# Mixture-of-experts blocks: the last three down-projections of a block issued between the next block's up-projections

**Trace summary.** One profiled execution on the slowest core, in us unless ns is written; L12 is line 12 of the kernel. 1 busy time (PEld: TensorE's weight loads), 2 busy tenths in 40 slices (PEclk: granted clock), 3 DMA queues, 4 the chain that ended last, 5 costly groups with the idle time before them and its releaser, 6 DMA issues.

```text
span 2133.4 us, 38294 instructions
## 1 busy us (share of the span) xinstructions
PE 1849.9 (87%) x12142; PEld 1468.3 (69%) x12142; DVE 1607.8 (75%) x3685; ACT 1309.1 (61%) x3728; POOL 1216.4 (57%) x1299
## 2 busy tenths in 40 slices
PE   5888899889998999999999999999841999999980
PEld 3666676666666766766666667667641999999980
DVE  6888878887887688788878877787651777777756
ACT  3556555655556676777777777777611676666650
POOL 5534533533354877777677767676207555555645
PEclk9999999999999999999999999999955999999995
DMA  5001100110001100000000000000005555555523
GB/s 217 25 25 30 46 25 26 35 41 25 25 26 41 35 26 26 26 26 25 26 26 26 26 26 26 26 26 11 11 18 212 179 207 206 195 191 189 190 82 112
DMA packets 83269, 147.38 MB, mean 69 GB/s; under 512 B 4656, under 2 KB 60464, under 8 KB 82736
## 3 DMA queue, kind: packets, MB, share of 16 engines
q1 hardware_dynamic: 80048, 137.14, 18.7%
q0 software_dynamic: 3072, 8.39, 1.2%
HBM read 127.16 MB, written 18.35 MB: 68 GB/s over the span
## 4 chain that ended last, share of the span: by engine, by line
PE 55%; DVE 20%; ACT 9%; POOL 8%; issue 8%; DMA 0%; ACTq 0%; POOLq 0%; DVEq 0%
PE bank L791 6%; PE bank L776 5%; PE bank L766 5%; PE bank L881 4%; PE bank L883 4%; PE bank L882 4%; DVE negmax L1159 4%; DVE probs L1171 4%; PE bank L786 3%; PE bank L806 3%; PE bank L762 3%; PE bank L808 3%; PE bank L807 3%; ACT probs L985 2%; DVE times_sin L1146 2%
## 5 line engine op out<-in xcount | busy, mean ns | idle before, releaser
L985 ACT ACTIVATE probs<-bank,negmax 128x128 f32<-128x128 f32 (+3 forms) x768 | 414.1, 539 | 278.0 <-DVE negmax L1159 275.9
L1159 DVE TENSOR_REDUCE negmax<-bank 128x1 f32<-128x128 f32 (+3 forms) x768 | 364.0, 474 | 148.1 <-PE bank L768 148.0
L1171 DVE TENSOR_SCALAR probs<-probs,rinv 128x128 f32<-128x128 f32 (+3 forms) x768 | 475.2, 619 | 0.1
L996 ACT ACTIVATE probsT<-bank 128x128 f32<-128x128 f32 (+3 forms) x768 | 343.0, 447 | 189.1 <-PE bank L776 186.1
L776 PE MATMUL bank<-identity,probs 128*128 128x128 f32 x1920 | 344.2, 278 | 27.2 <-ACT probsT L996 19.0
L593 POOL TENSOR_TENSOR times_cos<-projected,cosT 128x512 f32<-128x512 f32 x80 | 109.7, 1372 | 299.9 <-ACT projected L962 299.7
L776 PEld LDWEIGHTS bank<-identity,probs 128*128 128x128 f32 x1920 | 208.4, 142 | 82.3 <-issue 43.2
L881 PE MATMUL bank<-slot_hi,w_hi 128*128 128x256 f32 x736 | 210.5, 286 | 2.0 <-DVE slot_lo L1330 2.0
L882 PE MATMUL bank<-slot_lo,w_hi 128*128 128x256 f32 x736 | 208.7, 284 | 0.0
L883 PE MATMUL bank<-slot_hi,w_lo 128*128 128x256 f32 x736 | 208.7, 284 | 0.0
L626 POOL TENSOR_TENSOR q_hl<-projected,ones 64x512 fp32r<-64x512 f32 x128 | 136.7, 1068 | 121.7 <-issue 111.1
(11 more groups left out here) (184 smaller groups left out, 5119.5 us busy)
## 6 DMA issues: line engine op xcount, KB each, us to landing
w_even<-w_in_dram SPq DMA_DIRECT2D x36, 1024.0 KB, 7.0
w_odd<-w_in_dram SPq DMA_DIRECT2D x33, 1024.0 KB, 7.0
w_qkv<-wa_in_dram SPq DMA_DIRECT2D x16, 768.0 KB, 4.4
w_qkv<-wb_in_dram SPq DMA_DIRECT2D x16, 768.0 KB, 4.3
w_o<-oa_in_dram SPq DMA_DIRECT2D x16, 512.0 KB, 3.7
w_o<-ob_in_dram SPq DMA_DIRECT2D x16, 512.0 KB, 3.8
slot_tok<-slot_rows SPq DMA_DIRECT2D x23, 256.0 KB, 9.5
slot_results<-result SPq DMA_DIRECT2D x23, 256.0 KB, 2.2
```

Of the source, the lines that this page charges most:

```text
L985: act.activation(probs[:, i, 0:w], score_bank[unit % N_SCORE][:, 0:w], ACT.Exp, bias=negmax[:, i:i + 1], accum_out=rowsum[:, i:i + 1]).the ...
L996: act.activation(probsT[:, j % 2, i, 0:q + 1, q * P:(q + 1) * P], turn_bank[unit % N_TURN][:, 0:(q + 1) * P].rearrange("p (k n) -> p k n", ...
L1159: dve.tensor_reduce(negmax[:, i:i + 1], score_bank[unit % N_SCORE][:, 0:(Q_ORDER[unit % QT] + 1) * P], AX_X, ALU.max, negate=True).then_in ...
L1171: dve.tensor_scalar(probs[:, i, 0:w], probs[:, i, 0:w], rinv[:, i:i + 1], None, ALU.mult)\
```

**Old kernel.**

| | us |
|---|---|
| median of 3 runs | 2138.55 (2138.38 to 2143.84) |
| the profiled execution: time, span | 2135.32, 2133.4 |
| TensorE busy over the span | 1849.9 (87%) |
| VectorE, ScalarE, GpSimd busy | 1607.8 (75%), 1309.1 (61%), 1216.4 (57%) |
| expert blocks on TensorE, from the first transpose | 1642.7 to about 2073 |

**Reference program.**

```python
def moe(h, gate_w, w1, w2, w3):
    probs = softmax(t @ gate_w)
    topw, topi = top_k(probs, 2)
    topw = topw / topw.sum(-1)
    up = einsum('th,ehf->etf', t, w1)                 # h = 256, f = 1024
    gated = relu(up) * einsum('th,ehf->etf', t, w3)
    down = einsum('etf,efh->eth', gated, w2)
    out = einsum('eth,te->th', down, combine)
```

**Patch.**

`up` and `down` are now functions of the block. In the iterations 0, 1 and 2 of a block TensorE does `up` of the block and then `down` of the tiles 5, 6 and 7 of the block before. ScalarE and VectorE round and subtract the last tile of the block before in iteration 0; VectorE copies the finished result in iteration 3. The next block's tokens are transposed after `up` 5 in place of `up` 7. The weights of a block are split for the tiles 0 to 3 in the iterations 4 to 7 of the block before, and for the tiles 4 to 7 in the iterations 0 to 3 of the block itself. The first block and the last two stand outside the loop. GpSimd's and SyncE's code is unchanged.

```diff
+TURN_AT, TAKE_AT = 5, 6
...
             # TensorE
-                for f in range(FT + DOWN_LAG):
-                    if f < FT:
-                        up(f)
-                    if f == FT - 1 and not last:
+                for f in range(FT):
+                    up(j, par, f)
+                    if f == TURN_AT and not last:
                         turn_block(j + 1, 1 - par)
                     if f >= DOWN_LAG:
-                        down(f - DOWN_LAG)
+                        down(j, par, f - DOWN_LAG)
+                    elif not first:
+                        down(j - 1, 1 - par, f - DOWN_LAG + FT)
...
             # ScalarE
+                    if f:
+                        high(j, f - 1)
+                    elif not first:
+                        high(j - 1, FT - 1)
+                    if f == TAKE_AT and not last:
                         take_block(j + 1, 1 - par)
-                    if f >= SPLIT_LAG and not last:
+                    if f < FT - SPLIT_LAG:
+                        split_high(j, par, f + SPLIT_LAG)
+                    elif not last:
                         split_high(j + 1, 1 - par, f - SPLIT_LAG)
-            for f in range(FT):
+            for f in range(SPLIT_LAG):
                 split_high(0, 0, f)
             take_block(0, 0)
...
             # VectorE
+                    if f:
+                        low(j, f - 1)
+                    elif stored_before is not None:
+                        low(j - 1, FT - 1)
+                    if f == DOWN_LAG and stored_before is not None:
+                        take_result(j - 1, 1 - par, stored_before)
+                    if f == TAKE_AT and not last:
+                        take_block(j + 1, 1 - par)
+                    if f + SPLIT_LAG in DVE_LOW:
+                        split_low(j, par, f + SPLIT_LAG)
+                    elif f - SPLIT_LAG in DVE_LOW and not last:
+                        split_low(j + 1, 1 - par, f - SPLIT_LAG)
```

More of the change, by code:

```diff
@@ L867, in turn_block @@
                 mm.then_inc(block_turned, 1)
[L869 to L901, removed]
@@ new lines, in up @@
+            def up(j, par, f):
+                dst = up_bank[f % N_UP]
+                cols = slice(f * P, (f + 1) * P)
+                pe.wait_ge(product_ready, FT * j + f + 1)
+                if f in POOL_LOW:
+                    pe.wait_ge(w13_pool_ready, FT * j + low_count(f, POOL_LOW))
+                else:
+                    pe.wait_ge(w13_ready, FT * j + low_count(f, DVE_LOW))
+                for n in range(2):
+                    half = dst[:, n * SLOTS:(n + 1) * SLOTS]
+                    for k in range(KT):
+                        pe.matmul(half, w13_hi[:, n, k, cols], slot_hi[:, par, k, :], start=(k == 0), stop=False)
+                        pe.matmul(half, w13_hi[:, n, k, cols], slot_lo[:, par, k, :], start=False, stop=False)
+                        mm = pe.matmul(half, w13_lo[:, n, k, cols], slot_hi[:, par, k, :],
+                                       start=False, stop=(k == KT - 1))
+                mm.then_inc(up_ready, 1)
@@ new lines, in down @@
+            def down(j, par, f):
+                if f == 0:
+                    pe.wait_ge(result_ready, j + 1)
+                pe.wait_ge(w2_ready, FT * j + f + 1)
+                pe.wait_ge(gated_ready, FT * j + f + 1)
+                i = f % N_GATED
+                for a in range(SA):
+                    half, rows = down_bank[par][:, a * H:(a + 1) * H], slice(a * P, (a + 1) * P)
+                    pe.matmul(half, gated_hi[:, i, rows], w2_hi[:, f, :], start=(f == 0 and a == 0), stop=False,
+                              skip_group_check=True)
+                    pe.matmul(half, gated_hi[:, i, rows], w2_lo[:, f, :], start=False, stop=False,
+                              skip_group_check=True)
+                    mm = pe.matmul(half, gated_lo[:, i, rows], w2_hi[:, f, :], start=False, stop=(f == FT - 1),
+                                   skip_group_check=True)
+                mm.then_inc(down_done, 1)
@@ L903, in expert_block @@
+            def expert_block(j, par, first=False, last=False):
                 pe.wait_ge(block_T_ready, j + 1)
-                for f in range(FT + DOWN_LAG):
-                    if f < FT:
-                        up(f)
-                    if f == FT - 1 and not last:
+                for f in range(FT):
+                    up(j, par, f)
+                    if f == TURN_AT and not last:
                         turn_block(j + 1, 1 - par)
                     if f >= DOWN_LAG:
-                        down(f - DOWN_LAG)
+                        down(j, par, f - DOWN_LAG)
+                    elif not first:
+                        down(j - 1, 1 - par, f - DOWN_LAG + FT)
@@ L912, in _ @@
             turn_block(0, 0)
[L913 to L916, removed]
+            expert_block(0, 0, first=True)
+            with pe.Fori(0, (BLOCKS - 3) // 2) as pair:
+                for n in range(1, 3):
+                    expert_block(2 * pair + n, n % 2)
+            expert_block(BLOCKS - 2, 1)
+            expert_block(BLOCKS - 1, 0, last=True)
@@ L918, in _ @@
+            for f in range(FT - DOWN_LAG, FT):
+                down(BLOCKS - 1, 0, f)
         @block.scalar
@@ L1069, in split_high, with high @@
                     .then_inc(w13_high_ready, 1)
[L1071 to L1082, removed]
+            def high(j, f):
+                act.wait_ge(product_ready, PRODUCT0 + FT * j + f + 1)
+                act.activation(gated_hi[:, f % N_GATED, :], gated[:, f % N_GATED, :], ACT.Copy)\
+                    .then_inc(gated_high_ready, 1)
@@ new lines, in expert_block @@
+            def expert_block(j, par, first=False, last=False):
+                for f in range(FT):
+                    act.wait_ge(up_ready, FT * j + f + 1)
+                    act.activation(rectified[:, f % N_UP, :], up_bank[f % N_UP][:, 0:SLOTS], ACT.Relu)\
+                        .then_inc(relu_ready, 1)
+                    if f:
[3 more added lines that the diff above has]
+                    if f == TAKE_AT and not last:
@@ L1083, in expert_block @@
                         take_block(j + 1, 1 - par)
-                    if f >= SPLIT_LAG and not last:
+                    if f < FT - SPLIT_LAG:
+                        split_high(j, par, f + SPLIT_LAG)
+                    elif not last:
                         split_high(j + 1, 1 - par, f - SPLIT_LAG)
-            for f in range(FT):
+            for f in range(SPLIT_LAG):
                 split_high(0, 0, f)
             take_block(0, 0)
-            with act.Fori(0, BLOCKS // 2) as pair:
-                for par in range(2):
-                    expert_block(2 * pair + par, par)
@@ L1093, in _ @@
-            expert_block(BLOCKS - 1, 0, True)
+            expert_block(0, 0, first=True)
+            with act.Fori(0, (BLOCKS - 3) // 2) as pair:
+                for n in range(1, 3):
+                    expert_block(2 * pair + n, n % 2)
+            expert_block(BLOCKS - 2, 1)
+            expert_block(BLOCKS - 1, 0, last=True)
+            high(BLOCKS - 1, FT - 1)
             for b in range(B):
@@ L1341, in split_low, with low @@
                     .then_inc(w13_ready, low_step(f, DVE_LOW))
[L1343 to L1359, removed]
+            def low(j, f):
+                i = f % N_GATED
+                dve.wait_ge(gated_high_ready, FT * j + f + 1)
+                dve.tensor_tensor(gated_lo[:, i, :], gated[:, i, :], gated_hi[:, i, :].bitcast(F32),
+                                  ALU.subtract).then_inc(gated_ready, 1)
@@ L1360, in expert_block, with take_result @@
+            def take_result(j, par, stored_before):
                 dve.wait_ge(down_done, DOWN0 + FT * (j + 1))
-                dve.wait_ge(result_stored[par], 16 * (j // 2 + 1))
+                dve.wait_ge(result_stored[par], 16 * (stored_before + 1))
                 dve.tensor_copy(result[:, par, :, :], down_bank[par][:, :].rearrange("p (a h) -> p a h", a=SA))\
                     .then_inc(result_ready, 1)
-            for f in DVE_LOW:
-                split_low(0, 0, f)
-            take_block(0, 0)
@@ L1368, in _, with expert_block @@
[L1368 to L1371, removed]
+            def expert_block(j, par, stored_before=None, last=False):
+                for f in range(FT):
+                    i = f % N_GATED
+                    dve.wait_ge(relu_ready, FT * j + f + 1)
+                    dve.wait_ge(down_done, DOWN0 - N_GATED + FT * j + f + 1)
+                    dve.tensor_tensor(gated[:, i, :], up_bank[f % N_UP][:, SLOTS:2 * SLOTS],
+                                      rectified[:, f % N_UP, :], ALU.mult).then_inc(product_ready, 1)
+                    if f:
[10 more added lines that the diff above has]
+                        split_low(j + 1, 1 - par, f - SPLIT_LAG)
@@ new lines, in _ @@
+            for f in range(SPLIT_LAG):
+                if f in DVE_LOW:
+                    split_low(0, 0, f)
```

(9 more changed lines are left out.)

**Estimate beforehand.** TensorE was taken to bound the expert stage; removing 22 holes, read as 9.5 and 13.3 us, was to gain about 13 us, giving 2125.5 us, range 2121 to 2132, with a 0.84 chance of being faster.

**After the run.** New time over old: 0.9917, so faster.

The changed kernel takes 2119.98 us in the median of 4 runs (2117.86 to 2124.82), the kernel before 2138.47 us beside it (2134.29 to 2143.84). The ratio is 0.9917, with a 95% interval from 0.9896 to 0.9939: 13 to 22 us are gained, 18.5 us in the median (the forecast gain of 13 us lies at the lower edge). The profiled execution took 2124.82 us, with a span of 2123.1 us.

What follows compares the result with a forecast made beforehand.

Steps and rivals of the forecast that it cites:

- the forecast gain of 13 us: Expert stage: the sum of the 22 holes, taken between two rows' readings, nearer the larger; about 13 us.
- all 22 holes: TensorE's waits for a block's last tile, one per block: all lie on the path; 9.5 us on the matmul side.
- one hole per block: After a block's last up-projection, all that is left to win: about 0.6 us in a block of some 18 us.
- two rows of idle time: TensorE's 22 waits, read as 9.5 us on the matmul side and 13.3 us in the weight loads.
- the transposes and two down-projections: After a block's last up-projection, only these were said to cover the last tile's chain; the third down-projection waits.
- six us of cover: Up-projections of the next block, put into the hole, give the last tile's chain six more microseconds of TensorE work.
- the very last block keeps its hole: End of the expert stage: only the very last block was said to keep a hole after the change.
- chain of rectify, multiply, round and subtract: Steps on a block's last tile, too little covered by TensorE work, so a down-projection waits: 22 times.
- The landings: Weight loads get about one block, some 17 us, against landings of 7.0 and 9.5 us; later landings would cancel the gain.
- The copy of the result and a split in one iteration of VectorE: 678 and 1047 ns in about 2.2 us, with 1 us other work: half a microsecond behind, caught up two iterations later.
- The start gained nothing: Start of the expert stage: the first block waits 54.8 us for its gathered rows, whatever the order of the splits.

**Why the prediction was right in its direction and too small in its sum.**

**The main cause.** TensorE bounds the expert stage, and in each of 22 block changes it stalled, for 0.83 us on average in up to four places; the change removes all of them. By the starts of the matmuls this is 18.3 us: 13.0 us ahead of a block's last down-projection, 2.2 us ahead of the next block's first up-projection, and 3.1 us in the matmul right behind either stall. The stage went from 429.4 to 412.6 us, with a start that took 1.3 us longer in the profiled execution, at the lower granted clock.

**Right: the direction and the place.** The prediction said that all 22 holes lie on TensorE's path and go. The list of waits had 22 waits for the last tile's subtraction, 9.5 us; after the change it has none, and from 1880 to 1920 us TensorE is busy 40.00 of 40 us, before 39.14.

**The step that failed: the sum of what was to be won.** The prediction said that one hole per block is all that is left to win, took 13 us for it from two rows of idle time and forecast 2125.5 us, in a range from 2121 to 2132; the median was 2119.98 us. The stalls that went sum to 18.3 us. The hole itself was sized well (12.98 us). The term for the stalls around it was put at nothing: 5.3 us which no row of waits holds, because a matmul's record is 283 ns long while the next starts after 120 ns: a stall under 163 ns is covered by the modelled end. The Trainium skill, page "TensorE: Matmul & The Clock Gate", Part 2 "What happens when you issue a matmul", says that the drain of one matmul overlaps the filling of the next, so that matmuls follow each other faster than one of them lasts; the spacing in this trace agrees (120 ns from start to start, in records of 283 ns whose ends are modelled). Two kinds of stall hid there. At the seam, where one block's last down-projection meets the next block's first up-projection, TensorE waited for the next block's tokens: with the tokens taken earlier and nothing else changed, the starts there were 0.12 us apart in place of 0.22. A restart that is slower inside TensorE's loop has a part in it: at the last change of blocks, which stands outside, the kernel before did not stall. And the matmul behind a wait starts 0.19 to 0.20 us after its predecessor, not 0.12.

**Wrong in details: what covered the chain.** The prediction said that the transposes and two down-projections stand behind a block's last up-projection, and that the third waits. They are three (18 matmuls), and the fourth waits. It said that the new order adds six us of cover; 54 matmuls in place of the transposes and 18 are 6.5 us in place of 2.6, so it adds four. It said that the very last block keeps its hole; that block had none to keep, before or after, only a stall of 0.08 us ahead of its last but one down-projection. The sum did not hang on these.

**Half the story: why there was a hole.** The prediction named the chain of rectify, multiply, round and subtract, and the new order that gives it more cover. But its four steps are only 1.6 us of work, and lasted 2.8 us, since three of them stood behind a weight split in their engine's queue. In the last block, which has no splits behind it, the chain of the kernel before took 1.8 us and its last down-projection did not wait. With TensorE's old order, the splits spread over the block and the chain put ahead of the fourth split, the stage fell by 10.1 us and the time by 0.5% (ratio 0.9952, 0.9935 to 0.9969). Spreading the splits alone brought nothing (1.0003, 0.9992 to 1.0015). Putting the chain first alone moved the stall to the next block's start, and was slower (1.0034, 1.0019 to 1.0050). Of the 16.8 us some 10 were thus to be had without the roll. The other 7 are the seam, which cost 3.7 us before and 6.8 us in that kernel. It went with the tokens taken early in the two kernels that do so; that it would go in this one too was not tried.

**Right: the risks that did not come.** The landings stayed at about 7 and 9.6 us, and TensorE waited for weights or tokens in no block but the first. The copy of the result and a split in one iteration of VectorE delayed no matmul. The start gained nothing (54.6 us of waiting, before 54.8).

**Not foreseen: the earlier transposes are needed.** With the roll kept but the transposes put back behind the last up-projection, the stage took 449.4 us, 20 us longer than before the change.

**What to carry to other kernels.**

When an engine with overlapping records sets the pace, count its stalls by the spacing of starts and compare with the usual spacing; the list of waits shows only stalls longer than the overlap, and those shortened by it. Here it held 9.5 of 18.3 us, and 5.3 us were in stalls that it did not list at all. When a chain over other engines is late, look first at what stands ahead of each step in that engine's queue: work that isn't urgent may do the delaying, and moving it only helps if its new place has room. If work that hid another wait is moved away, move that wait's source earlier in the same change.

**What the runs showed of the hardware that was not expected.**

- After a wait for VectorE the first matmul starts at a distance that depends on the place in the program. It is 0.146 us after the end of the subtraction that it waits for (22 of 22 within 1 ns in the kernel before). It is 0.246 us after the end of the tokens' low part (median at the seams in the kernel before, 0.247 with the old order and both edits of the splits) where the block's code stands in TensorE's loop. Where it stands outside, it is 0.054 to 0.056 us: in the first block of the changed kernel, in the first and the last two blocks of the changed kernel with the tokens late, and in the last block of the two kernels of the old order that put the chain first. The same waits stand there, so it is not their number. Inside the loop the counts waited for are worked out from the loop's counter, outside they are constants; that this is the difference was not tried.
- VectorE's weight split (128x512, two inputs) takes 0.68 us when GpSimd does no tensor work during it (25 records of the changed kernel), and 1.22 us where GpSimd works during more than half of it (24 records). The Trainium skill, page "SBUF — State Buffer", section "Who interferes with whom", says that a VectorE instruction with two inputs in SBUF contends with a GpSimd instruction that reads SBUF; the trace agrees. Its mean fell from 1047 to 903 ns with the change, which the order of the work alone brought about: the instructions are the same.
